# Moving stacks, stores and loads between two queues, loading masks one at a time and turning the last group on TensorE alone, in a graph attention layer

## The edit

The last group has no spilled unit any more: TensorE turns all eight of its units, VectorE moves one half of the unit that is new there and ScalarE the other. Pool's queue, not SyncE's, places the queries of the last four heads for the first half of the tiles, and issues the stores of all four batches. SyncE's queue loads the first batch's residual one spill earlier, and issues the sixth group's fill ahead of the last of the four query stacks q1, not behind it. From the fifth mask on, a mask's load waits for three more units' maxima, and is issued after the mask before it is made, no longer two together. Pool's order of work is written out: the bias of the last values goes ahead of the first mask, the first batch's residual ahead of the sixth mask, and loads of later residuals are set apart from the additions.

```diff
 SPILLED = 1
-DVE_HALVES = ((2, 1), (4, 0), (4, 1), (5, 0), (7, 1))
+DVE_HALVES = ((1, 0), (2, 1), (4, 0), (4, 1), (5, 0), (7, 1))
...
-ADD_FROM = (0, 0, 0, 1, 2, PAIRS - 1)
...
 def spilled(u):
-    return u % GROUP_UNITS == SPILLED
+    return u % GROUP_UNITS == SPILLED and u < LAST_UNITS
...
         def load_x_res(queue, i, done):
-            if i == PAIRS - 1:
-                queue.wait_ge(out_p, DMA * GH * NG)
-            elif i > 0:
-                queue.wait_ge(out_st, DMA * GH * BATCHES[i - 1][1])
+            if i > 0:
+                queue.wait_ge(out_p, DMA * GH * BATCHES[i - 1][1])
             for n in range(*BATCHES[i]):
                 for j in range(GH):
                     queue.dma_start(x_res[HD * j:HD * (j + 1), n % NG], by_block(x, n, j)).then_inc(done, DMA)
...
-            sp.wait_ge(kq_lo, EARLY_BLOCKS)
-            for j in range(GH):
-                stack_q0(sp, KC - 1, j)
+            sp.wait_ge(kq_lo, BLOCK_ORDER.index((K1, KC - 1)) + 1)
+            stack_k(KC - 1, 0)
             spill_blocks(0)
-            stack_k(KC - 1, 0)
             stack_k(KC - 1, 1)
             fill_turned(0)
             stack_k(KC - 1, 2)
...
+            load_x_res(sp, 0, xr_ld[0])
             spill_and_fill(1)
-            load_x_res(sp, 0, xr_ld[0])
             spill_and_fill(2)
             spill_and_fill(3)
...
@@ -406,29 +401,26 @@
                 stack_q1(j)
                 if j == 1:
                     spill_blocks(5)
-            fill_turned(5)
-            store(sp, 0, out_st)
+                if j == 2:
+                    fill_turned(5)
             spill_and_fill(6)
             write_sums(1)
             read_sums(1)
             spill_and_fill(7)
-            store(sp, 1, out_st)
             spill_and_fill(8)
             spill_and_fill(9)
...
             write_sums(PAIRS - 1)
-            spill_blocks(11)
             read_sums(PAIRS - 1)
-            fill_turned(11)
...
-            sp.wait_ge(out_p, DMA * GH * (NG + 1))
-            sp.wait_ge(out_st, DMA * (GH * 2 * NG + 1 + PAIR))
+            sp.wait_ge(out_p, DMA * GH * BLOCKED)
+            sp.wait_ge(out_st, DMA * (1 + PAIR))
...
-            def load_adj(t):
+            def load_adj(t, after):
                 if t < 2 * PAIR:
                     pool.wait_ge(m_done, t - DVE_MASKS + 1)
                 else:
-                    pool.wait_ge(max_done, PAIR_UNITS * (t // PAIR - 1))
+                    pool.wait_ge(max_done, PAIR_UNITS * (t // PAIR - 1) + after)
                 pool.dma_start(mask[t % (2 * PAIR)][:], adj[P * t:P * (t + 1), :]).then_inc(adj_ld[t % PAIR], DMA)
...
-            for c in range(KC - 1):
+            for c in range(KC):
                 pool.wait_ge(kq_lo, BLOCK_ORDER.index((Q0, c)) + 1)
...
-                if i > 0:
-                    load_x_res(pool, i, xr_ld[i])
-                if i == PAIRS - 1:
-                    pool.dma_start(x_last, last_cols(x, D - 2 * P, 2 * P)).then_inc(xl_ld, DMA)
...
-            def finish_late():
...
+            def split_late():
+
                 for m in range(EARLY_BLOCKS, BLOCKS):
...
-            load_adj(2)
-            load_adj(3)
-            for t in range(DVE_MASKS, NT):
+            def make_mask(t):
...
-                if t == DVE_MASKS:
-                    finish_late()
-                if t + 1 >= 2 * PAIR:
-
-                    for i in range(ADD_FROM[t + 1 - 2 * PAIR], ADD_FROM[t + 2 - 2 * PAIR]):
-                        add_x(i)
-                        if i == PAIRS - 2:
-                            store(pool, i, out_p)
-                if t % PAIR and t + 1 < NT:
-                    load_adj(t + 1)
-                    load_adj(t + 2)
-                if t == NT - 1:
-                    add_x(PAIRS - 1)
-                    store(pool, PAIRS - 1, out_p)
+
+            load_adj(2, 0)
+            load_adj(3, 0)
+            add_bias()
+            make_mask(2)
+            split_late()
+            make_mask(3)
+            load_adj(4, 3)
+            make_mask(4)
+            load_adj(5, 3)
+            add_x(0)
+            store(pool, 0, out_p)
+            make_mask(5)
+            load_adj(6, 3)
+            load_x_res(pool, 1, xr_ld[1])
+            make_mask(6)
+            load_adj(7, 3)
+            add_x(1)
+            make_mask(7)
+            store(pool, 1, out_p)
+            load_x_res(pool, 2, xr_ld[2])
+            add_x(2)
+            store(pool, 2, out_p)
+            load_x_res(pool, PAIRS - 1, xr_ld[PAIRS - 1])
+            pool.dma_start(x_last, last_cols(x, D - 2 * P, 2 * P)).then_inc(xl_ld, DMA)
+            add_x(PAIRS - 1)
+            store(pool, PAIRS - 1, out_p)
             add_last_x()
...
                 exponentials_of(u + 10)
                 move(u + 8, 1)
                 exponentials_of(u + 11)
+                if n == GROUPS - 2:
+                    move(u + 9, 1)
                 move(u + 10, 0)
                 exponentials_of(u + 12)
                 move(u + 11, 0)
...
             for n in range(GROUPS):
                 u = GROUP_UNITS * n
-                turn_probs(u + SPILLED)
+                if n < GROUPS - 1:
+                    turn_probs(u + SPILLED)
                 masked_max(u + 4)
+                if n == GROUPS - 1:
+                    move_pt(u + 1, 0)
                 masked_max(u + 5)
                 move_pt(u + 2, 1)
                 masked_max(u + 6)
...
             def wait_moved(units, half):
                 for dve, moved in ((True, moved_by_dve), (False, moved_by_act)):
                     pe.wait_ge(moved, last_move(units, half, dve))
-                pe.wait_ge(fill_ld, DMA * GH * ((units + GROUP_UNITS - 1 - SPILLED) // GROUP_UNITS))
+                pe.wait_ge(fill_ld, DMA * GH * sum(spilled(u) for u in range(units)))
...
                     turn_probs(0, 0)
                 scores(u + 4)
                 turn_probs(u, 1)
+                if n == GROUPS - 1:
+                    turn_probs(u + 1, 0)
+                    turn_probs(u + 1, 1)
                 if n == 0:
```

More of the change, by code:

```diff
@@ L499, in add_last_x, with add_bias @@
                 nc.gpsimd.tensor_tensor(cols, o_sb[:, BLOCKED % NG].rearrange("p (s n) -> p s n", s=PAIR), cols, ALU.add).then_inc(x_added, 1)
-            def finish_late():
+            def add_bias():
                 pool.wait_ge(bv_ld, DMA)
```

## What the kernel has to compute

```python
B, N, D, H = 8, 1024, 384, 12        # HD = 32; x: (8, 1024, 384), adj: (8, 1024, 1024), fp32
h = maximum(layernorm(x), 0)
q, k, v = (split_heads(h @ W + b) for W, b in ((Wq, bq), (Wk, bk), (Wv, bv)))
scores = einsum('bhqd,bhkd->bhqk', q, k) / sqrt(HD) + beta * adj[:, None]
scores = where(adj[:, None] > 0, scores, -9e15)
out = x + merge_heads(einsum('bhqk,bhkd->bhqd', softmax(scores), v))
```

## The kernel as it stood

| | before |
|---|---|
| median of 3 runs | 250.96 us |
| profiled execution: its own time, its span on the slowest core | 248.37 us, 246.2 us |
| spans of the 8 cores | 236.7 to 246.2 us |
| TensorE matmul (PE) | 224.8 us busy, 91% of the span |
| VectorE (DVE) | 199.4 us, 81% |
| ScalarE (ACT) | 181.1 us, 74% |
| GpSimd (POOL) | 124.3 us, 50% |
| chain that ended last, by engine | PE 76%, DMA 12%, SyncE's queue 5% |

### Profiler output for the unedited kernel

How to read it: one execution, slowest core, us unless ns; L and a number is a source line. 1 busy time by engine, 2 the same in 40 slices (tenths; PEclk the granted TensorE clock), 3 DMA queues, 4 the chain that set the end, 5 groups by cost and what they waited for, 6 DMA issues and landing times.

```text
span 246.2 us, 5481 instructions; the slowest of 8 cores (236.7 to 246.2 us)
## 1 busy us (share of the span) xinstructions
PE 224.8 (91%) x1952; PEld 177.9 (72%) x1952; DVE 199.4 (81%) x352; ACT 181.1 (74%) x330; POOL 124.3 (50%) x145
## 2 busy tenths in 40 slices
PE   7999999999599995999999816999999999999954
PEld 7887899888377774677777613787777778777753
DVE  2989945789669999499999940899999999999722
ACT  2465311899659999399999940799999999999900
POOL 2131990799970016999201089906957300596150
PEclk9999999999989999899999975899999999999979
DMA  6990899968965475531589796843646454563740
GB/s 137 278 296 37 188 268 218 264 153 174 224 97 125 70 163 138 88 85 16 99 198 165 181 239 111 128 73 55 134 70 103 119 87 87 86 135 52 129 121 24
DMA packets 76342, 33.35 MB, mean 135 GB/s; under 512 B 66326, under 2 KB 69916, under 8 KB 76316
## 3 DMA queue, kind: packets, MB, share of 16 engines
q1 hardware_dynamic: 73196, 26.58, 51.3%
q0 software_dynamic: 3120, 6.43, 11.7%
HBM read 15.64 MB, written 7.91 MB: 96 GB/s over the span
## 4 chain that ended last, share of the span: by engine, by line
PE 76%; DMA 12%; SPq 5%; DVE 2%; ACT 2%; issue 2%; POOL 0%; DVEq 0%
PE ps_t L1021 24%; PE ps_s L1001 17%; PE ps_o L1043 15%; DMA pT<-turned 7%; PE ps_s L955 7%; DMA turned<-blocks 4%; PE ps_o L984 3%; PE ps_t L984 3%; PE ps_o L955 3%; SPq L354 2%; PE ps_s L1055 2%; SPq L341 2%; PE ps_s L967 1%; DMA xb<-in_x 1%; DVE blocks L813 1%
## 5 line engine op out<-in xcount | busy, mean ns | idle before, releaser
L803 DVE CUSTOM_DVE_ANT_0 prob<-ps_s,mask 128x1024 f32<-128x1024 f32 x96 | 115.3, 1217 | 22.5 <-PE ps_s L1001 20.7
L612 ACT ACTIVATE prob<-prob,nmax 128x1024 f32<-128x1024 f32 x96 | 110.7, 1157 | 11.1 <-DVE nmax L803 11.1
L1021 PE MATMUL ps_t<-ident,prob 128*128 128x128 f32 x672 | 85.4, 275 | 0.0
L1021 PEld LDWEIGHTS ps_t<-ident,prob 128*128 128x128 f32 x672 | 78.0, 142 | 10.0 <-issue 0.8
L624 ACT COPY pT<-ps_t 128x512 f32<-128x512 f32 x108 | 60.4, 584 | 24.8 <-PE ps_t L1021 24.7
L1001 PE MATMUL ps_s<-ks,qs 96*128 96x512 f32 x192 | 64.0, 433 | 1.1 <-DMA qs<-xb 1.1
L1043 PE MATMUL ps_o<-pT,v 128*32 128x256 f32 x704 | 46.3, 407 | 12.5 <-DMA pT<-turned 9.5
L1043 PEld LDWEIGHTS ps_o<-pT,v 128*32 128x32 f32 x704 | 22.5, 115 | 30.9 <-issue 20.9
L825 DVE COPY pT<-ps_t 128x512 f32<-128x512 f32 x60 | 40.6, 678 | 3.0 <-PE ps_t L1021 2.3
L1001 PEld LDWEIGHTS ps_s<-ks,qs 96*128 96x128 f32 x192 | 31.2, 192 | 13.3 <-issue 9.4
L525 POOL TENSOR_SCALAR m_tmp<-mask 128x512 f32<-128x512 f32 x12 | 23.2, 1933 | 19.8 <-DMA mask<-in_adj 18.5
(11 more groups left out here) (76 smaller groups left out, 174.1 us busy)
## 6 DMA issues: line engine op xcount, KB each, us to landing
turned<-blocks SPq DMA_DIRECT2D x48, 128.0 KB, 3.4
pT<-turned SPq DMA_DIRECT2D x48, 128.0 KB, 3.0
ks<-k_stage SPq DMA_DIRECT2D x36, 128.0 KB, 4.5
mask<-in_adj POOLq DMA_DIRECT2D x6, 512.0 KB, 8.1
qs<-xb SPq DMA_DIRECT2D x12, 192.0 KB, 3.9
qs<-xb POOLq DMA_DIRECT2D x24, 64.0 KB, 3.9
mask<-in_adj SPq DMA_DIRECT2D x2, 512.0 KB, 10.5
x_res<-in_x POOLq DMA_DIRECT2D x28, 32.0 KB, 2.8
```

The lines of the kernel that those rows point to most:

```text
L612: nc.scalar.activation(p[:], p[:], ACT.Exp, bias=nmax[pair % 2][:, s, h:h + 1], scale=-1.0, accum_out=rsum[pair % 2][:, h % GH, h // GH, s ...
L803: nc.vector.tensor_tensor_reduce(out=prob[u % P_SLOTS][:], in0=ps_s[:, b:b + 2, :], in1=mask[t % (2 * PAIR)][:].rearrange("p (a n) -> p a ...
L1021: last = nc.tensor.transpose(ps_t[TURN[u, half] % T_BANKS][:, 0, P * k:P * (k + 1)], prob[u % P_SLOTS][:, cols], ident[:])
```

## On the chip

Run time went down by 3.4%.

The kernel after the change takes 241.49 us (median of 4 runs, 240.85 to 242.38) beside 250.10 us for the kernel before on the same chip: a ratio of 0.966, 95% interval [0.960, 0.973], which is 8.6 us. The profiled execution took 240.85 us; the spans of its cores run from 233.0 to 238.4 us (before: 236.7 to 246.2 us).

What follows compares the result with a forecast made beforehand. The prediction took TensorE to bound the kernel, losing time mainly in waits for units sent through DRAM. It summed 8.5 us from waits and slow products and 3.6 us from the last group to 12 us: 250.96 to 239.0 us, range 234 to 246.

Steps and rivals of the forecast that it cites:

- What bounds the kernel: Whole kernel: TensorE bounds it, busy 91% of the span, losing time mainly in waits for units that go through DRAM.
- the second cost: TensorE after a wait: the product behind it also runs slow, 3.64 us where the steady stage takes 1.86 us.
- the forecast's two slow products: Products behind waits for fills: two, at 1.8 us extra each, of which two thirds were to go.
- Two causes of the sixth group's wait, two thirds taken away: Paired mask loads and the fill behind the query stacks: removing both saves two thirds of 9.5 us waits and slow products.
- The last group: Last product: dropping spill, store and fill saves 2.8 us wait and 1.7 us slowness, less 0.9 us transposes: 3.6 us.
- the rival: Pool's queue: twelve stores ahead of mask 5 delay masks, VectorE stalls, some 3 us lost, 254 us; slower at 0.04.
- The term for fills and slow products: TensorE's waits for fills and the slow products behind them: two thirds of both go, given as 8.5 us.

## Afterwards

### Why the forecast held in sign and range, and where its sum missed

**The main cause.** The kernel gained 8.6 us (ratio 0.966, interval 0.960 to 0.973), mainly because the sixth group's product no longer waits for its spilled unit (the unit that goes round through DRAM, written by the spill and read back by the fill): from the fifth group's product to the sixth's the eight cores took 20.9 us in the mean before and 16.2 us after, of a mean gain in span of 6.8 us. With the fill, the masks and the first store put back together, that stage took 21.1 us again and the kernel 245.15 us (ratio 0.984). What held the gain down is the first batch's residual load, which now delays the second group's spill: with it put back the kernel took 232.86 us (ratio 0.932).

**What bounds the kernel: right.** The forecast took TensorE as the bound, and the waits for units that go round through DRAM as its loss. TensorE's busy share rose from 91 to 93%, and where the sixth group's wait fell away the first half of its product ran at the steady rate on six of eight cores: 1.93 us, where it took 3.3 to 3.6 us on all eight before. The granted clock shows the second cost. In the first of these two rows (columns: PE, PEld, DVE, ACT, POOL busy, PEclk, DMA share, GB/s), of the slowest core before, TensorE works on the product that follows the wait, at half its clock, 1.2 GHz; in the second it runs the second half of that group's product, a few steps on, at 2.4 GHz:

```profile
core 1: us, PE busy (x) PEld busy (x) DVE busy (x) ACT busy (x) POOL busy (x), PEclk, DMA share, GB/s
149.80:153.50 3.70, 3.65 (x33) 1.69 (x33) 0.00 (x0) 0.00 (x0) 3.62 (x4) 0.50 0.60 91
...
159.00:161.00 2.00, 2.00 (x34) 0.98 (x33) 2.00 (x5) 2.00 (x4) 0.43 (x1) 1.00 0.80 159
```

Ahead of the slow product TensorE had stood idle for 6.6 us. But not every wait cost twice: behind the third group's waits before the change, 1.5 to 4.2 us, the product ran slow on two of eight cores only. So the forecast's two slow products, read from the slowest core, were too many for the mean.

**Two causes of the sixth group's wait, two thirds taken away: right in mechanism, but the two do not add.** The stage lost 4.6 us of the 6.8 us that it had above the 14.07 us of a stage without waits, which is 68%. Each cause alone brings most of the lost time back: with only the fill behind the last query stack the stage took 19.8 us and the kernel 246.36 us (ratio 0.993); with only the masks two together 19.2 us and 244.53 us (ratio 0.982). The fill is issued about 11 us after the start of the fifth group's product both before and after the change (10.9 us before, 10.8 us after, on core 5: 137.13 less 126.26 us, and 139.23 less 128.44 us); with the fill alone put back it was 12.2 us. What differs is what moves beside it. After the whole change it landed in 2.8 us, and had been issued before Pool sent its mask and twelve residual loads. Put back behind the last stack it landed in 6.86 us, and was still being issued when Pool sent them. With the masks together it landed in 8.62 us, beside two masks and the same residual loads, some 4 us earlier in the stage. These loads come from Pool's queue and the fill from SyncE's. So the traces read as if both parts count because together they keep the fill clear of Pool's loads; whether the masks or the residual loads slow it was not tested, and before the change no residual loads were near it. The Trainium skill says in "DMA: Bandwidth & Descriptors", section "Issuing engines are not separate DMA queues", that transfers started by different engines run on the same 16 DMA engines and interleave; the 6.86 us and 8.62 us agree.

**The new wait at the second group: not seen, and the largest miss.** The forecast counted what the change takes away and passed over the first batch's residual load, which now stands ahead of the second group's spill on SyncE's queue. Twelve loads of 32 KB took 6.28 us to issue; the spill went out at 74.08 us and not at 68 us, and the second group's product waited 1.3 to 5.3 us on every core. The stage grew from 15.3 to 18.0 us in the mean. With that load alone put back behind the second group's fill the kernel took 232.86 us (ratio 0.932, interval 0.918 to 0.947), 8.6 us less than the whole change: where the load stands takes back half of the gain of the rest of the change (0.932 beside 0.966). The same section of the Trainium skill calls the time that an engine takes to start a transfer usually small beside the transfer; one load here agrees, with 0.52 us of issuing and 2.4 us to land (the median before), but twelve in a row held the queue for 6.28 us. The granted clock shows the second cost here too: in the mean over the eight cores it was 0.973 before, 0.987 after the change and 0.999 with that load put back. By the stages, 5.0 us of the 8.1 us of mean span stand at the second and third group; the rest is 1 us at each of the first product, the sixth group and the four groups behind it. Of that rest, the first product's and the sixth group's are not shown to be the load's: the kernel with only the last group's unit sent through DRAM again has the load in its new place, and its first product comes at 64.3 us and its sixth group's stage takes 15.1 us all the same.

**The last group: right on the path, mis-sized in the time.** The forecast gave its part 3.6 us, read from the slowest core, where the last product took 5.37 us at a lowered clock. In the mean over the cores the wait ahead of that product was 2.4 us, not 2.8 us, and the product took 4.6 us and only fell to 3.8 us, 0.9 us and not 1.7 us; the eight more transposes cost 0.9 us, as forecast. The stages from the tenth group's product to the end fell from 36.1 to 33.6 us, 2.5 us. Alone, on the kernel before, it gave a ratio of 0.9997 (0.995 to 1.004), so 1.2 us at most; the mean span fell by 1.5 us and that of the slowest core by 0.7 us. Taken out of the whole change, it moved the time from 241.49 to 241.86 us (ratios 0.966 and 0.968), which the intervals do not separate; the mean span rose by 1.4 us and that of the slowest core by 0.8 us. In the run with this part alone, 1.1 us were lost again between the last store's issue and the end of the span, on all cores alike; no row shows on what.

**Pool's fuller queue: the rival did not come true.** The forecast named late masks behind Pool's twelve stores as the strongest way to a slower kernel. Pool's busy time rose from 124.3 to 144.3 us, and VectorE's idle time ahead of the masked maxima fell, from 22.5 to 17.6 us, of which 14.4 us stand behind TensorE's scores. It waited for a mask on one core of eight, for 1.0 us, and for Pool's additions on three, for 1.2 us at most. With the first store back on SyncE's queue beside the two other parts the time did not rise above that of the fill alone, so the store's queue was no cause that these runs can show.

**Left open.** The third group's product waited 1.5 to 4.2 us before and does not wait after (16.8 to 15.3 us, and what is left there is the slow product behind the second group's wait; 14.1 us without that wait). Whether it was the masks alone is not settled: with masks two together, the second group's wait had moved them behind that fill.

The sum in short: 12 us were forecast and 8.6 us came. (The term for fills and slow products was given as 8.5 us; two thirds of 9.5 and of 3.6 us are 8.7 us.) The mean span of the cores fell by 6.8 us: 4.6 us at the sixth group and 1.4 us at the third, together 6.0 us where the forecast had 8.5 us; 2.5 us from the tenth group's product to the end, where it had 3.6 us (and of these 1.2 us at most reach the time); 1.0 us elsewhere; and 2.7 us lost at the second group, which the forecast put at nothing. That the time fell within the range, 234 to 246 us, is in part luck: without the loss that it did not count, the same change takes 232.86 us, below the range. There the mean span falls by 14.9 us, with 5.7 us at the sixth group, 2.7 us at the third, 2.6 us from the tenth group's product to the end, 2.7 us up to the second group's product and 1.0 us from the sixth to the tenth; the forecast had neither of the last two.

### What to carry to other kernels

A queue issues in order (here the spill went out 6 us later behind twelve loads): read a moved load not by its bytes but by what stands behind it in the queue, and by when that is due. Where two causes hold the same transfer up, taking one away may win little: here 0.7% was left of a gain of 3.4% with the fill alone put back, and 1.8% with the masks alone. So undo each alone before naming one, and look at what else such an edit moves in time. A gain read at the end of the slowest core's trace is not yet a gain in the time, which is the slowest of eight cores' sums of waits; read it on all cores first.

### What was not expected of the hardware

Issuing a small load cost no less than issuing a larger transfer: on SyncE's queue twelve loads of 32 KB took 6.28 us, 0.52 us each, and the four pieces of a fill, 128 KB each, 1.70 us, 0.42 us each. The second group's fill after the change landed in 2.81 us (counted from the issue of the piece that landed last), with no mask or stack near it, and the sixth's, of the same size, in 8.62 us where two masks of 512 KB were sent 1.0 us ahead of it and twelve residual loads with it.
